# Depthwise 7x7 convolution as 64x64 and 32x32 array tiles, with the variance on ScalarE, in a fused two-layer kernel

### Which function is being tuned?

```python
x = x + L0(gn(x));  x = x + L1(gn(x))          # gn: mean and variance over 2 channels x 256 x 256
def L0(x, w1, b1, w2, b2):                     # x: (16, 64, 256, 256)
    pooled = mean(x, axis=(2, 3))
    hdn = gelu(pooled @ w1 + b1)               # 16 units
    weights = sigmoid(hdn @ w2 + b2).reshape(b * c, 1, 7, 7)
    xp = pad(x, 3, mode='reflect')
    return conv(xp, weights, feature_group_count=b * c)
def L1(x, q_table):                            # 8x8 blocks
    X = einsum('ij,ncpjqk,lk->ncpiql', D, blocks(x), D)    # DCT
    return clip(round(X / q_table), -128, 127)
```

### Which lines change?

The convolution of a strip's own rows, before two 128x128 products for each channel of the pair, becomes for each of the two column shifts one 64x64 product on each diagonal half, and two 32x32 products for the weights that cross the middle (rows 64 to 95 to output rows 32 to 63, and rows 32 to 63 to output rows 64 to 95). The second channel's output halves are swapped in PSUM, so that the halo's tiles lie elsewhere on the array. Loads of halo and edges, and the stores, follow this layout; stores go out one pair at a time. The variance and the square root go to ScalarE. The parts of the kernels' computation are at other steps. Four buffers (two of them the output's) take the first loads for the statistics, and LEAD grows by 4.

```diff
-LEAD = PS + 24
+LEAD = PS + 28
-PE_MLP = {5: (1,), 6: (2,), 10: (7,)}
-ACT_MLP = {6: (2,), 7: (4,), 8: (5,)}
-DVE_MLP = {4: (0,), 7: (4,), 8: (5,), 9: (6,)}
-DVE_BANK_MLP = {5: (1,), 6: (2,), 10: (7,)}
-DVE_LATE_MLP = {6: (3,)}
-POOL_MLP = {6: (3,), 7: (5,)}
+PE_MLP = {2: (1,), 3: (2,), 10: (7,)}
+ACT_MLP = {3: (2,), 6: (4,), 8: (5,)}
+DVE_MLP = {1: (0,), 4: (3,), 6: (4,), 8: (5,), 9: (6,)}
+DVE_BANK_MLP = {2: (1,), 3: (2,), 10: (7,)}
+POOL_MLP = {4: (3,), 6: (5,)}
...
+        early = [xs[0], xs[1], ot[0], ot[1]]
+        EARLY = LEAD // 2
...
-        NX, NHALO, NEDGE, NOUT = 4, 8, 9, 4
+        NX, NHALO, NEDGE, NOUT = 4, 8, 6, 8
...
+            def load_early(m):
+                if m > 3:
+                    sp.wait_ge(stat_read, n(2 * m - 7))
+                sp.dma_start(early[m % 4][:, :, :], x_pair[2 * m:2 * m + 2, :, :].rearrange("d (p r) w -> p d (r w)", r=4))\
+                  .then_inc(early_in[m % 4], 16)
...
-            def store_duo(m, par):
-                sp.wait_ge(o_ready, n(2 * m + 1))
-                to = out_pair[2 * m:2 * m + 2, :, :].rearrange("d (l q r) w -> q l d (r w)", q=4, r=4)
+            def store(i):
+                sp.wait_ge(o_ready, n(i))
+                base = out_pair[i]
                 for q in range(4):
-                    sp.dma_start(to[q], ot[par][32 * q:32 * q + 32, :, :]).then_inc(out_sent[par], 16)
+                    to = bass.AP(tensor=base.tensor, offset=base.offset + 4 * q * W,
+                                 ap=[[(H + 4 * (q ^ 2) - 4 * q) * W, 2], [STRIP * W, 16], [1, 4 * W]])
+                    sp.dma_start(to, ot[i // 2 % 2][32 * q:32 * q + 32, i % 2, :]).then_inc(out_sent[i // 2 % 2], 16)
...
-                if store:
-                    store_duo(d - 2, par)
+                if stores:
+                    store(2 * d - 4)
                 if halo and par:
                     load_edges(sp, d // 2 + 2, hpar)
+                if stores:
+                    store(2 * d - 3)
...
             def conv(i, k):
...
+                def inside(s, ch, rows, size, orows, first=False):
+                    to = orows ^ (64 * ch)
+                    return pe.matmul(ps_conv[par][to:to + size, ch, :],
+                                     w[rows:rows + size, c + ch, P * s + orows:P * s + orows + size],
+                                     s0[par][rows:rows + size, s:NCB + s, 16 * ch:16 * ch + 16], start=first, stop=False,
+                                     skip_group_check=True)
+                for s in range(2):
+                    for ch in range(2):
+                        for half in range(2):
+                            inside(s, ch, 64 * half, 64, 64 * half, first=(s == 0))
                 for ch in range(2):
-                    lane = slice(16 * ch, 16 * ch + 16)
-                    to = ps_conv[par][:, ch, :]
-                    for s in range(2):
-                        pe.matmul(to, w[:, c + ch, P * s:P * (s + 1)], s0[par][:, s:NCB + s, lane], start=(s == 0), stop=False,
-                                  skip_group_check=True)
+                    inside(0, ch, 64, 32, 32)
+                    inside(0, ch, 32, 32, 64)
                 for end in range(2):
                     for ch in range(2):
-                        rows, to = 64 * (ch ^ end), 96 * end
+                        rows, to = 64 * (1 - end), (96 * end) ^ (64 * ch)
...
+                for ch in range(2):
+                    inside(1, ch, 64, 32, 32)
+                    inside(1, ch, 32, 32, 64).then_inc(conv_done, 1)
 
             def group_moments(e, b, parts):
                 pe.wait_ge(sq_done, n(2 * e + 1))
                 if e > 0:
-                    pe.wait_ge(gmom_read, e)
+                    pe.wait_ge(bias_ready, e)
...
-            def sqrt(e):
-                act.wait_ge(var1_ready, e + 1)
-                nc.scalar.activation(std1[e % 2][:, :], var1[e % 2][:, :], ACT.Sqrt).then_inc(std1_ready, 1)
+            def deviation(e):
+                par = e % 2
+                act.wait_ge(gmom_read, e + 1)
+                nc.scalar.activation(msq[par][:, :], gmom[par][:, 0, :], ACT.Square).then_inc(msq_done, 1)
+                act.wait_ge(msq_done, e + 1)
+                for u in range(2):
+                    last = nc.scalar.activation(var[par][:, u:u + 1], msq[par][:, u:u + 1], ACT.Relu,
+                                                bias=gmom[par][:, 1, u:u + 1], scale=-1.0)
+                last.then_inc(var_done, 1)
+                act.wait_ge(var_done, e + 1)
+                nc.scalar.activation(std1[par][:, :], var[par][:, :], ACT.Sqrt, bias=eps[:, 0:1]).then_inc(std1_ready, 1)
...
-            def variance(e):
...
+            def moments(e):
                 dve.wait_ge(gmom_product, n(e))
-                v_.tensor_copy(gmom[par][:, :, :], ps_small[:, 0:4].rearrange("p (s u) -> p s u", s=2)).then_inc(gmom_read, 1)
-                mean, second = gmom[par][:, 0, :], gmom[par][:, 1, :]
-                dve.wait_ge(gmom_read, e + 1)
-                v_.scalar_tensor_tensor(nmsq[par][:, :], mean, -1.0, mean, ALU.mult, ALU.mult).then_inc(nmsq_done, 1)
-                dve.wait_ge(nmsq_done, e + 1)
-                v_.scalar_tensor_tensor(evar[par][:, :], nmsq[par][:, :], EPS, second, ALU.add, ALU.add).then_inc(evar_done, 1)
-                dve.wait_ge(evar_done, e + 1)
-                v_.tensor_scalar(var1[par][:, :], evar[par][:, :], EPS, None, ALU.max).then_inc(var1_ready, 1)
+                v_.tensor_reduce(gmom[e % 2][:, :, :], ps_small[:, 0:8].rearrange("p (s u c) -> p s u c", s=2, c=2),
+                                 AX.X, ALU.add).then_inc(gmom_read, 1)
```

More of the change, by code:

```diff
@@ L84, in constants @@
                         shift[56 * part + 8 * dy + c, orow, 8 * row + c] = bf
-    shifth = np.zeros((KG, 4, 2, P), np.uint16)
+    shifth = np.zeros((KG, 4, P), np.uint16)
     for slot in range(4):
[L87 to L95, removed]
+        for end in range(2):
+            orow = 12 * end + slot
+            for q in range(2):
+                for r, row in enumerate(HALO_ROWS[end][q]):
+                    if row is not None and 0 <= row - orow + PAD < TAPS:
+                        for c in range(16):
+                            at = 64 * (1 - end) + 32 * q + 16 * r + c
+                            shifth[16 * (row - orow + PAD) + c, slot, at] = bf
     i, k = np.arange(8), np.arange(8)[:, None]
@@ L149, in build @@
         shift = sb("shift", [KG, 16 * P], BF16)
-        shifth = sb("shifth", [KG, 4 * 2 * P], BF16)
+        shifth = sb("shifth", [KG, 4 * P], BF16)
         dct = sb("dct", [P, 64])
@@ L176, in build @@
         gmom = [sb(f"gmom{i}", [P, 2, 2]) for i in range(2)]
-        nmsq, evar, var1, std1, r0, vr, vrr, sc, bias = ([sb(f"{n}{i}", [P, 2]) for i in range(2)] for n in
-                                                         ("nmsq", "evar", "var1", "std1", "r0", "vr", "vrr", "sc", "bias"))
+        msq, var, std1, r0, vr, vrr, sc, bias = ([sb(f"{n}{i}", [P, 2]) for i in range(2)] for n in
+                                                 ("msq", "var", "std1", "r0", "vr", "vrr", "sc", "bias"))
+        eps = sb("eps", [P, 1])
+        early = [xs[0], xs[1], ot[0], ot[1]]
+        EARLY = LEAD // 2
         w2s = wm[1][:, :, :].rearrange("p c s -> p (c s)")[0:HID, 0:C * NQ]
@@ L189, in build @@
         stat_in = [sem(f"stat_in{i}") for i in range(2)]
+        early_in = [sem(f"early_in{i}") for i in range(4)]
         x_in = [sem(f"x_in{i}") for i in range(2)]
@@ L209, in build @@
         gmom_read = sem("gmom_read")
-        nmsq_done = sem("nmsq_done")
-        evar_done = sem("evar_done")
-        var1_ready = sem("var1_ready")
+        msq_done = sem("msq_done")
+        var_done = sem("var_done")
         std1_ready = sem("std1_ready")
@@ L273, in load_halo @@
                     top = src[:, first:first + 15 * STRIP, :].rearrange("d (a r) w -> a d (r w)", r=STRIP)
-                    at = 64 * ch + 32 * q + 16 * ch + 1
+                    at = 64 + 32 * q + 16 * ch + 1
                     engine.dma_start(ht[par][at:at + 15, :, 0:(2 - q) * W], top[:, :, 0:(2 - q) * W]).then_inc(h_in[par], 16)
@@ L277, in load_halo @@
                     low = src[:, first:first + 15 * STRIP, :].rearrange("d (a r) w -> a d (r w)", r=STRIP)
-                    at = 64 - 64 * ch + 32 * q + 16 * ch
+                    at = 32 * q + 16 * ch
                     engine.dma_start(ht[par][at:at + 15, :, 0:(2 - q) * W], low[:, :, 2 * q * W:(q + 2) * W])\
@@ L283, in load_edges @@
             by_row = x_pair[4 * m:4 * m + 4, :, :].rearrange("d (c h) w -> h c d w", h=H)
[L284 to L290, removed]
-        NX, NHALO, NEDGE, NOUT = 4, 8, 9, 4
+            for row, at, r in ((3, 64, 0), (2, 64, 1), (1, 96, 0), (254, 15, 0), (253, 15, 1), (252, 47, 0)):
+                engine.dma_start(ht[par][at:at + 17:16, :, r * W:(r + 1) * W], by_row[row]).then_inc(edge_in[par], 16)
+        NX, NHALO, NEDGE, NOUT = 4, 8, 6, 8
         PARAMS = 4
```

(127 more changed lines are left out.)

### What does the profiler show before the change?

The page is one execution under the profiler, slowest core; times in us unless marked ns, Lnnn a source line. Parts: engine busy times, 40 slices in busy tenths (PEclk is TensorE's granted clock), DMA queues, the critical chain, the costliest instruction groups (busy, mean ns, idle before and its releaser), DMA issues.

```text
span 3829.3 us, 60461 instructions
## 1 busy us (share of the span) xinstructions
PE 3474.6 (91%) x18048; PEld 1365.5 (36%) x18048; DVE 3291.1 (86%) x6389; ACT 2481.4 (65%) x5664; POOL 2521.0 (66%) x4146
## 2 busy tenths in 40 slices
PE   1689999899999989999998999989999899999997
PEld 1333333333333333333333333333333333333332
DVE  5789889888998989989898998989979898896786
ACT  0467676676766667676676766667666676766665
POOL 0367666676666667766676666766666676666776
PEclk9999999999999999999999999999999999999998
DMA  9789989898998989999898998989989898996775
GB/s 264 229 229 260 249 233 261 228 259 238 251 254 230 271 227 250 259 235 257 230 261 238 253 257 225 267 233 249 257 234 256 227 266 239 250 236 158 190 182 135
DMA packets 324844, 912.15 MB, mean 238 GB/s; under 512 B 59782, under 2 KB 96646, under 8 KB 324503
## 3 DMA queue, kind: packets, MB, share of 16 engines
q1 hardware_dynamic: 318260, 902.52, 87.2%
q10 hardware_dynamic: 6259, 5.77, 0.7%
HBM read 639.63 MB, written 268.44 MB: 237 GB/s over the span
## 4 chain that ended last, share of the span: by engine, by line
PE 43%; DVE 31%; POOL 10%; DMA 5%; issue 4%; SPq 3%; ACT 3%; POOLq 0%; ACTq 0%
PE ps_conv L486 23%; DVE ot L851 7%; PE ps_x L513 6%; PE ps_conv L491 6%; DMA xs<-in_x 5%; DVE st L719 4%; POOL v L384 4%; PE ps_gen L460 4%; DVE nmsq L821 3%; DVE s L805 3%; DVE s L811 2%; DVE var L825 2%; ACT xq L630 2%; PE ps_gen L448 2%; PE ps_small L504 2%
## 5 line engine op out<-in xcount | busy, mean ns | idle before, releaser
L486 PE MATMUL ps_conv<-s,wm 128*128 128x512 f32 x4096 | 1941.9, 618 | 29.2 <-DVE s L812 26.4
L384 POOL TENSOR_TENSOR v<-v,xf 128x1024 f32<-128x1024 f32 x512 | 1208.5, 2360 | 41.4
L486 PEld LDWEIGHTS ps_conv<-s,wm 128*128 128x128 f32 x4096 | 758.2, 195 | 1094.5 <-issue 917.5
L609 ACT ACTIVATE v<-ps_conv,c 128x512 f32<-128x512 f32 x1024 | 703.4, 687 | 640.5 <-PE ps_conv L491 513.2
L379 POOL CAST xf<-xq 128x512 f32<-128x512 int8 x512 | 312.3, 610 | 1068.9 <-ACT xq L630 1068.5
L513 PE MATMUL ps_x<-v,dct 64*64 64x512 f32 x4096 | 578.3, 635 | 153.1 <-ACT xq L630 151.6
L630 ACT ACTIVATE xq<-ps_x,bias,sc 128x1024 int8<-128x1024 f32 x512 | 618.4, 1208 | 148.2 <-DVE bias L841 136.5
L719 DVE BATCH_NORM_STATS2 st<-xs 128x6 f32<-128x512 f32 x1024 | 638.6, 667 | 69.3 <-DMA xs<-in_x 68.7
L617 ACT ACTIVATE squares<-ps_conv,c 128x512 bf16<-128x512 f32 x1024 | 692.5, 687 | 0.0
L851 DVE STREAM_TRANSPOSE ot<-v 128x1024 f32<-128x1024 f32 x512 | 632.0, 1234 | 42.4 <-POOL v L384 42.1
L805 DVE STREAM_TRANSPOSE s<-xt 128x992 f32<-128x992 f32 x512 | 611.2, 1194 | 19.3 <-PE ps_conv L491 17.5
(11 more groups left out here) (116 smaller groups left out, 2495.5 us busy)
## 6 DMA issues: line engine op xcount, KB each, us to landing
xs<-in_x SPq DMA_DIRECT2D x256, 1024.0 KB, 8.4
out<-ot SPq DMA_DIRECT2D x1024, 256.0 KB, 6.2
xt<-in_x SPq DMA_DIRECT2D x1016, 256.0 KB, 4.8
ht<-in_x SPq DMA_DIRECT2D x504, 120.0 KB, 8.5
ht<-in_x SPq DMA_DIRECT2D x504, 60.0 KB, 8.6
ht<-in_x SPq DMA_DIRECT2D x756, 4.0 KB
ht<-in_x SPq DMA_DIRECT2D x378, 8.0 KB
xt<-in_x ACTq DMA_DIRECT2D x8, 256.0 KB, 7.7
```

The lines of the kernel that those rows point to most:

```text
L384: nc.gpsimd.tensor_tensor(v[i % 4][:, :, :], v[i % 4][:, :, :], xf[:, :, :], ALU.add)\
L486: pe.matmul(to, w[:, c + ch, P * s:P * (s + 1)], s0[par][:, s:NCB + s, lane], start=(s == 0), stop=False, skip_group_check=True)
L609: nc.scalar.activation(v[k % 4][:, ch, :], ps_conv[k % 2][:, ch, :], ACT.Identity, bias=c0[:, at:at + 1], accum_out=sums[:, 0, k % 2, ch:c ...
```

### How long did it take before?

| | before |
|---|---|
| median of 3 runs | 3833.09 us (3832.82 to 3833.3) |
| profiled execution: time, span | 3831.27 us, 3829.3 us |
| TensorE matmul busy | 3474.6 us (91%) |
| VectorE busy | 3291.1 us (86%) |
| ScalarE busy | 2481.4 us (65%) |
| GpSimd busy | 2521.0 us (66%) |
| mean granted TensorE clock | 0.976 |
| DMA | 912.15 MB, mean 238 GB/s |

### What did the forecast say?

TensorE was taken to set the pace at 3500 us, the convolution saving 330 us, with a DMA floor of about 3390 just below; since two limits so close never mesh fully, 3540 us was expected, range 3420 to 3720.

### Did it help?

Change in run time: +83.9%.

| | before | after |
|---|---|---|
| median | 3833.2 us (3832.82 to 3833.61, 4 runs) | 7050.07 us (7049.48 to 7050.77, 4 runs) |
| TensorE matmul busy | 3474.6 us (91%) | 4055.1 us (58%) |
| VectorE busy | 3291.1 us (86%) | 2844.7 us (40%) |
| ScalarE busy | 2481.4 us (65%) | 2640.2 us (37%) |
| DMA | 912.15 MB, 238 GB/s | 913.43 MB, 130 GB/s |

The ratio is 1.839, 95% interval 1.836 to 1.842. The bytes are nearly the same; the rate at which they move has nearly halved, and no compute engine is busy for more than 58%.

A forecast was written before the change was run, and what follows sets the result against it.

The forecast's parts named there:

- the bytes stay the same: In the DMA transfers, stores included: bytes unchanged, so 848 MB ahead of the last 379 us need about 3050 us.
- The floor of the DMA engines: Over the whole kernel: about 3050 us at 279 GB/s plus a tail of some 340, about 3390 us.
- The tiles: In TensorE's convolution: 4.74 us per pair becomes about 4.1, 0.6 us less, 330 us over 512 pairs.
- groups of four disjoint tiles overlap: In the convolution: two sets of four disjoint 64x64 tiles take about 2.2 us in place of 3.68 per pair.
- the first 32x32 tiles share their microsecond with the halo's: In the convolution: four 32x32 tiles run within the halo's microsecond; the other four need about 0.9 us more.
- The rival: In the convolution: 40 instructions per pair start 0.13 us apart, 5.2 us instead of 4.74, near 4050 us; slower had chance 0.12.
- VectorE loses some 350 us: On VectorE: the variance's two slow steps go to ScalarE, some 350 us of 3291 busy, so VectorE can follow.
- the spread of the kernels' computation: In the computation of the kernels: spreading it gives something back; no size was given.

### Why was the prediction wrong?

**The main cause: the new store uses two DMA engines.** Forecast was 3540 us, measured 7050. The prediction read the change as one of TensorE and VectorE, and of the stores it said only that the bytes stay the same. That step failed. The bytes did stay, but the new store moves its 128 KB as 2 halves of 16 rows, 4 KB each; in stretches with stores alone the DMA share was 0.13, two of 16 engines, at 52 GB/s, and a store took 2.23 us to issue in the median, against 0.43 for one of twice the size before. Since one queue issues stores and loads one after the other, 2048 stores held the loads back: the chain that ended last went 88% through this queue. Two runs show it from both sides. With the eight stores of a duo regrouped as 16 rows of 2 pieces, same number and size, the changed kernel took 3687.7 us; with only the two-halves store put into the kernel before, that one took 7056.5 us. With stores of an outermost dimension of 4 the kernel before took 4638.8 us, at a share of 0.25 in such stretches, so here the number of engines follows the outermost dimension.

These rates account for the time. As an estimate, if two engines carry all 268.4 MB that are written and an eighth of the 639.5 MB that are read (taken as spread evenly over all 16), at 52 GB/s, they need 6.7 ms; four engines with a quarter of the reads, at 91 GB/s, need 4.7 ms. Measured were 7.05 and 4.64 ms.

The Trainium skill states the rule for the number of engines, in "DMA: Bandwidth & Descriptors", section "Why a DMA increments its semaphore by 16 and not by 1": a transfer uses the largest number of engines up to 16 that divides the slowest dimension (not counting those of size 1) of both access patterns. The traces agree: shares of 0.13 and 0.25 for 2 and 4. Only the side in HBM was varied here; the buffer's side always had 16, 32 or 128 partitions.

**The floor of the DMA engines.** The prediction put a floor of about 3390 us under the time, with the bytes moved at 279 GB/s, and called the DMA engines the next bound. It took for granted that all 16 engines carry every transfer. With the stores regrouped so that all engines carry them this bound did not show either: the share from 288 to 3300 us was 0.98 at 256 GB/s, but the chain that ended last had 0% on DMA, 39% on TensorE and 34% on GpSimd, and the queue waited 838 us for compute. Nor is a share near 1 one rate: the kernel before moved 305 GB/s at a share of 1.01 from 1908.5 to 1913 us.

**The tiles.** The prediction took the convolution of a pair from 4.74 us to about 4.1, worth 330 us. This failed too. At full clock it took 4.81 us, start to start, where the full array had taken 4.60. That groups of four disjoint tiles overlap held: sixteen 64x64 instructions took 1.83 us, where 2.2 were forecast. That the first 32x32 tiles share their microsecond with the halo's, whose places on the array are others, did not: each group of eight took 0.91 to 1.0 us, one after the other, five groups in all. Counted in steps nothing was saved. In the records of single instructions, one on the full array or four on tiles that start within 0.03 us of each other make a step; the next step starts about 0.43 us later, or 0.53 where the tile size changes. Before, a pair took eight steps on the full array and two of halo tiles; now it takes ten of tiles, with more changes of size. With the regrouped stores, the full array was 44 us faster than the tiles (3644.0 against 3687.7 us). So although the time with the regrouped stores, 3687.7 us, lies in the range that was forecast (3420 to 3720), that would have been luck: the gain did not come from the tiles.

**The rival.** The prediction's way to a slower time was 40 instructions that start no faster than 0.13 us apart, for 5.2 us a pair and 4050 us. It had the direction of the tiles' cost right, but not the reason: with half the columns in the 32x32 products, a group of eight took 0.63 instead of 1.06 us, and 0.13 us was only the mean of eight instructions that start four at a time. Why eight disjoint tiles do not run at once stays open.

**VectorE loses some 350 us.** Held: the two slow steps of the variance had taken 324 us (205 and 119), and busy time went from 3291.1 to 2844.7 us, and to 2862.4 with regrouped stores. Some 95 us of the rest are small steps of the kernels' computation that ran faster at their new places, one of them in 0.29 instead of 2.18 us in the mean; why was not tried. What VectorE, the spread of the kernels' computation, the early buffers and the rest brought together shows in the run with regrouped stores and the full array, 5% faster than before; which of them brought how much was not tried.

The lower mean clock, 0.764 against 0.976, goes with the stores: TensorE stood still in the stretches of stores, with the two-halves store alone in the kernel before it was 0.76, and with regrouped stores 0.994.

### What carries over to other kernels?

A diff that rewrites the access pattern of a transfer can change its speed even when bytes and row length stay: read the outermost dimension of both sides, and keep it at 16 or a multiple of 16. In a trace, a DMA share that stands at a simple fraction (0.13, 0.25) while a queue is busy issuing says that the transfers sit on a few engines; the bandwidth of the whole looks low, and engines seem to wait for loads that are merely queued behind them. Before pricing a gain on one engine, check that what feeds it is moved unchanged.

### What did the runs show of the hardware that was not expected?

- An issue on the SyncE queue took 0.43 us in the median with 16 engines and 1.96 to 2.23 us with two, for 128 KB: the queue stood behind the engines it used, at a DMA share of 0.13. With 512 KB on four engines, at a share of 0.25, it took 1.33 us.
- Groups of eight instructions on four disjoint float32 tiles of 512 columns took 0.91 to 1.0 us, whether 64x64, 64x32 or 32x32; two such groups on eight disjoint tiles took 1.98 us. A step of four 64x64 tiles took as long as one instruction on the full array, about 0.43 us.
